# Four groups of nodes on 128 partitions in GIN, with a folded weight product, on-chip weight copies and shared transposes elsewhere

### What does this kernel compute?

```python
# 1. GIN: L = 4 layers, H = 32 hidden channels
for l in range(L):
    S = segment_sum(X[src], dst)
    Z = (1.0 + eps[l]) * X + S
    h = relu(bn(Z @ W1[l].T + b1[l], g1[l], bt1[l]))     # bn: mean and variance over the nodes
    h = relu(bn(h @ W2[l].T + b2[l], g2[l], bt2[l]))
    X = h @ W3[l].T + b3[l]
# 2. edge MLP
h = relu(concat([x[src], x[dst], edge_attr_64]) @ W1.T + b1)
messages = h @ W2.T + b2
agg = segment_sum(messages, dst)
x = relu(concat([x, agg]) @ U1.T + c1) @ U2.T + c2
# 4. interaction
Wij = shifted_softplus(edge_attr_20 @ W_f.T + b_f) * edge_weight
agg = segment_sum((x @ W_in.T + b_in)[dst] * Wij, src)
```

### What was edited?

GIN's nodes are put in four groups of 7, 6, 6 and 6 tiles. Hidden channel c of group g lives on partition 32 g + c, so that the tables have 875 columns and 128 partitions. W2 becomes a block diagonal 128 x 128 matrix, the joined weights likewise, and the 32-column weights are shifted within zeros so that each group's product lands on its own partitions. The two batch norms of a layer join the groups' means and variances by two matmuls with a matrix of group shares. The adjacency product's loop takes four node tiles a turn.

In the edge MLP the attribute weights are loaded once and copied to the tiles by GpSimd, and W2 is multiplied by the lower half of U1 ahead of the last products. In the interaction stage two visits share one transpose of 112 columns and one copy out of PSUM. The arrays that the host lays out follow (tiled or block diagonal copies of the same weights).

```diff
+    GROUPS = range(D // GH)
+    COUNTS = [NT // 4 + (g < NT % 4) for g in GROUPS]
+    FIRST = [sum(COUNTS[:g]) for g in GROUPS]
+    FULL = min(COUNTS)
+    LONG, SHORT = COUNTS[0] * P, FULL * P
+    assert COUNTS == [FULL + 1] + [FULL] * 3
+    HALF = (LONG + 1) // 2
+    SIDES = [(7, 0, HALF), (0, HALF, LONG)]
+    RELUS = [(D, 0, HALF), (D, HALF, SHORT), (GH, SHORT, LONG)]
+    NR = len(RELUS)
...
+    def tile_of(slot):
+
+        return FIRST[slot % 4] + slot // 4
...
+    def at_group(wide, g):
+        return wide[:, 3 * GH - g * GH:3 * GH - g * GH + D]
+
+    def within_group(g, c0, c1):
+
+        return c0, min(c1, COUNTS[g] * P)
...
+        @block.gpsimd
+        def _(eng):
+            eng.memset(blank, 0.0).then_inc(s_zero, 1)
+            eng.memset(w1e, 0.0).then_inc(s_zero, 1)
+            eng.memset(fold, 0.0).then_inc(s_zero, 1)
+            eng.memset(parts[:, :, 3 * GH:YW], 1.0).then_inc(s_ones, 1)
...
             def affine(l, n):
-                for j, c0, cw in PIECES:
-                    eng.wait_ge(s_zb[n], l * NP + j + 1)
-                    ins = eng.bn_stats(stats[:, 6 * j:6 * j + 6], zb[:, c0:c0 + cw])
+                for r, (tall, c0, c1) in enumerate(RELUS):
+                    if r < 2:
+                        eng.wait_ge(s_zb[n], l * 2 + r + 1)
+                    ins = eng.bn_stats(stats[0:tall, 6 * r:6 * r + 6], zb[0:tall, c0:c1])
                 step(ins)
-                eng.bn_aggr(mv, stats.rearrange("p (j f) -> p j f", f=6)).then_inc(s_var[n], 1)
+                step(eng.bn_aggr(mv, stats[:, 0:12].rearrange("p (j f) -> p j f", f=6)))
+                eng.bn_aggr(mv[0:GH, :], stats[0:GH, :].rearrange("p (j f) -> p j f", f=6)).then_inc(s_var[n], 1)
+                eng.wait_ge(s_mean[n], l + 1)
+                eng.tensor_copy(mean, MEAN)
+                step(eng.tensor_tensor(delta, mv[:, 0:1], MEAN, ALU.subtract))
+                eng.scalar_tensor_tensor(within, delta, delta, mv[:, 1:2], ALU.mult, ALU.add).then_inc(s_dev[n], 1)
                 eng.wait_ge(s_sd[n], l + 1)
                 step(eng.reciprocal(scale, sd))
                 step(eng.tensor_tensor(scale, scale, vector(3 * n + 1, l), ALU.mult))
-                step(eng.tensor_tensor(tmp, mv[:, 0:1], scale, ALU.mult))
+                step(eng.tensor_tensor(tmp, mean, scale, ALU.mult))
                 eng.tensor_tensor(shift, vector(3 * n + 2, l), tmp, ALU.subtract).then_inc(s_aff[n], 1)
...
                 for n in range(2):
-                    for j, c0, cw in PIECES:
-                        eng.wait_ge(s_z[n], l * NP + j + 1)
-                        eng.activation(zb[:, c0:c0 + cw], ps[0:GH, j, 0:cw], ACT.Identity,
+                    for side, (b, c0, c1) in enumerate(SIDES):
+                        eng.wait_ge(s_z[n], l * 2 + side + 1)
+                        eng.activation(zb[:, c0:c1], ps[:, b, 0:c1 - c0], ACT.Identity,
                                        bias=vector(3 * n, l)).then_inc(s_zb[n], 1)
-                    eng.wait_ge(s_var[n], l + 1)
-                    eng.activation(sd, mv[:, 1:2], ACT.Sqrt, bias=epsc).then_inc(s_sd[n], 1)
+                    eng.wait_ge(s_both[n], l + 1)
+                    eng.activation(sd, VAR, ACT.Sqrt, bias=epsc).then_inc(s_sd[n], 1)
                     eng.wait_ge(s_aff[n], l + 1)
-                    for j, c0, cw in PIECES:
-                        eng.activation(h[:, c0:c0 + cw], zb[:, c0:c0 + cw], ACT.Relu, bias=shift,
-                                       scale=scale).then_inc(s_h[n], 1)
-            for j in ACT_P:
-                _, c0, cw = PIECES[j]
-                eng.wait_ge(s_x, j + 1)
-                eng.activation(X[:, c0:c0 + cw], ps[:, j, 0:cw], ACT.Identity, bias=b3[:, GL - 1:GL])
+                    for tall, c0, c1 in RELUS:
+                        eng.activation(h[0:tall, c0:c1], zb[0:tall, c0:c1], ACT.Relu, bias=shift[0:tall, :],
+                                       scale=scale[0:tall, :]).then_inc(s_h[n], 1)
...
+            def spread(l, n):
+
+                eng.wait_ge(s_var[n], l + 1)
+                eng.matmul(MEAN, fold, mv[:, 0:1], start=True, stop=True).then_inc(s_mean[n], 1)
+                eng.wait_ge(s_dev[n], l + 1)
+                eng.matmul(VAR, fold, within, start=True, stop=True).then_inc(s_both[n], 1)
...
+                if l == 0:
+                    for b, s0, s1 in halves:
+                        for s in range(s0, s1):
+                            t = tile_of(s)
+                            ins = eng.matmul(ps[0:P, b, (s - s0) * GH:(s - s0 + 1) * GH], T[0][:, t * P:(t + 1) * P], w1,
+                                             start=True, stop=True)
+                        ins.then_inc(s_y, 1)
+                else:
+                    for i in range(FULL + 1):
+                        c1 = (i + 1) * P
+                        eng.wait_ge(s_h[1], (l - 1) * NR + (1 if c1 <= HALF else 2 if c1 <= SHORT else 3))
+                        b, at, tall = i // 4, i % 4 * D, D if i < FULL else GH
+                        ins = eng.matmul(ps[0:P, b, at:at + tall], h[0:tall, i * P:c1], joined[l - 1][0:tall, 0:tall],
                                          start=True, stop=True)
-                    ins.then_inc(s_y, 1)
+                        if i in (3, FULL):
+                            ins.then_inc(s_y, 1)
...
-                tile(0, True, False)
-                with eng.Fori(1, NT - 1) as s:
-                    tile(s, False, False)
-                tile(NT - 1, False, True)
...
+                def four(i, first):
+                    for g in GROUPS:
+                        for j, c0, cw in PIECES:
+                            if isinstance(i, int):
+                                w, m = parts[:, 4 * i + g, 0:YW - 1], adj[:, FIRST[g] + i, c0:c0 + cw]
+                            else:
+                                w = parts[:, bass.ds(i * 4 + g, 1), 0:YW - 1].rearrange("p o c -> p (o c)")
+                                m = adj[:, bass.ds(i + FIRST[g], 1), c0:c0 + cw].rearrange("p o c -> p (o c)")
+                            eng.matmul(ps[0:YW - 1, j, 0:cw], w, m, start=first and g == 0, stop=False, skip_group_check=True)
+
+                four(0, True)
+                with eng.Fori(1, FULL) as i:
+                    four(i, False)
+                for j, c0, cw in PIECES:
+                    eng.matmul(ps[0:YW - 1, j, 0:cw], parts[:, 4 * FULL, 0:YW - 1], adj[:, FULL, c0:c0 + cw],
+                               start=False, stop=True, skip_group_check=True).then_inc(s_sum, 1)
...
-                    eng.matmul(ps[0:GH, j, 0:cw], merge[l], S[0:YW - 1, c0:c0 + cw], start=True, stop=False)
-                    eng.matmul(ps[0:GH, j, 0:cw], w_own, source[:, c0:c0 + cw], start=False, stop=True).then_inc(s_z[0], 1)
-                for j, c0, cw in PIECES:
-                    eng.wait_ge(s_h[0], l * NP + j + 1)
-                    eng.matmul(ps[0:GH, j, 0:cw], w2[:, l * GH:(l + 1) * GH], h[:, c0:c0 + cw],
...
+                for side, (b, c0, c1) in enumerate(SIDES):
+                    if side:
+
+                        eng.wait_ge(s_sa, l * len(ACT_P) + 1)
+                    if l:
+                        eng.matmul(ps[:, b, 0:c1 - c0], joined_e[l - 1], h[:, c0:c1], start=True, stop=False,
+                                   skip_group_check=True)
+                    for g in GROUPS:
+                        d0, d1 = within_group(g, c0, c1)
+                        n0, n1 = FIRST[g] * P + d0, FIRST[g] * P + d1
+                        if l == 0:
+                            eng.matmul(ps[:, b, 0:d1 - d0], at_group(w1e, g), T[0][:, n0:n1], start=g == 0, stop=False,
+                                       skip_group_check=True)
+                        for j in range(n0 // PW, (n1 - 1) // PW + 1):
+                            if j in ACT_P:
+                                eng.wait_ge(s_sa, l * len(ACT_P) + ACT_P.index(j) + 1)
+                            else:
+                                eng.wait_ge(s_sv, l * len(DVE_P) + DVE_P.index(j) + 1)
+                        ins = eng.matmul(ps[:, b, 0:d1 - d0], at_group(merge[l], g), S[0:YW - 1, n0:n1],
+                                         start=False, stop=g == 3, skip_group_check=True)
+                    ins.then_inc(s_z[0], 1)
+                spread(l, 0)
...
+                for side, (b, c0, c1) in enumerate(SIDES):
+                    eng.wait_ge(s_h[0], l * NR + (3 if side else 1))
+                    eng.matmul(ps[:, b, 0:c1 - c0], w2[:, l * D:(l + 1) * D], h[:, c0:c1],
                                start=True, stop=True).then_inc(s_z[1], 1)
-            for j, c0, cw in PIECES:
...
@@ edge_mlp @@
...
-            eng.wait_ge(s_count, 1)
-            eng.dma_start(qw3[FE:128, 0:HELD, :],
-                          a["mlp_w1e"].unsqueeze(1).to_broadcast([FE, HELD, D])).then_inc(s_late, 16)
...
+            def spread(w0, w1):
+
+                eng.tensor_copy(qw3[FE:128, w0:w1, :],
```

(147 more changed lines are left out.)

137 lines of the change are left out of this document (65 added, 72 removed).

### What does the profiler show before the change?

The page is one execution under the profiler, slowest core; times in us unless marked ns, Lnnn a source line. Parts: engine busy times, 40 slices in busy tenths (PEclk is TensorE's granted clock), DMA queues, the critical chain, the costliest instruction groups (busy, mean ns, idle before and its releaser), DMA issues. The chain is left out here.

```text
span 2882.3 us, 48856 instructions
## 1 busy us (share of the span) xinstructions
PE 2450.8 (85%) x9708; PEld 1529.6 (53%) x9709; DVE 1705.2 (59%) x5122; ACT 850.0 (29%) x1992; POOL 1354.8 (47%) x1326
## 2 busy tenths in 40 slices
PE   3577778888798998887999699969986899999997
PEld 1233355443688888874544354435444455555554
DVE  7999911223577777764246625652674666666665
ACT  1233302223122222211111311031103566666663
POOL 2200000000377777761876277537760676666660
PEclk9999977777655555557999899979998555555556
DMA  0000000000444444440111011101113222222220
GB/s 9 3 0 0 0 25 0 0 0 3 120 119 117 118 119 119 117 123 29 16 18 14 6 17 17 12 9 17 17 14 109 67 62 58 58 58 58 57 58 28
DMA packets 199096, 129.09 MB, mean 45 GB/s; under 512 B 137404, under 2 KB 182284, under 8 KB 197891
## 3 DMA queue, kind: packets, MB, share of 16 engines
q0 software_dynamic: 40224, 60.17, 9.9%
q1 hardware_dynamic: 151294, 59.17, 8.3%
q10 hardware_dynamic: 7398, 7.88, 1.0%
HBM read 107.59 MB, written 13.34 MB: 42 GB/s over the span
## 5 line engine op out<-in xcount | busy, mean ns | idle before, releaser
L1600 PE MATMUL ps<-adj,small 125*128 (+1 forms) x3150 | 631.3, 356 | 0.0
L1325 POOL DMA_INDIRECT edge_rows<-pay,small x425 | 513.6, 1209 | 129.3 <-issue 126.5
L1774 POOL DMA_INDIRECT adj<-h_rows,adj x416 | 396.3, 953 | 184.5 <-issue 102.2
L1600 PEld LDWEIGHTS ps<-adj,small 125*128 125x128 bf16 x3150 | 311.3, 99 | 275.0 <-issue 12.5
L1009 POOL DMA_INDIRECT work<-p_rows,small x416 | 396.7, 954 | 127.2 <-issue 107.4
L1178 PE MATMUL ps<-work 128*128 x1024 | 294.9, 441 | 23.5 <-DVE work L1067 20.2
L1945 PEld LDWEIGHTS ps<-adj 128*128 128x128 f32 x928 | 214.8, 321 | 153.9 <-issue 99.9
L987 POOL IOTA small<- 104x2 f32 x1 | 0.1, 133 | 628.1 <-POOLq L103 628.1
L1945 PE MATMUL ps<-adj 128*128 128x125 f32 x928 | 281.1, 456 | 3.1 <-DVE work L1849 2.7
L1935 PE MATMUL ps<-adj 48*128 48x256 f32 x464 | 282.9, 712 | 0.0
L1189 PE MATMUL ps<-small,work 128*128 128x64 f32 x1024 | 248.9, 397 | 36.0 <-issue 35.1
(11 more groups left out here) (315 smaller groups left out, 3221.9 us busy)
## 6 DMA issues: line engine op xcount, KB each, us to landing
work<-dst_all SPq DMA_DIRECT2D x256, 64.0 KB
work<-edge_attr SPq DMA_DIRECT2D x256, 64.0 KB
edge_rows<-pay,small POOLq DMA_INDIRECT x425, 2.7
work<-p_rows,small POOLq DMA_INDIRECT x416
adj<-h_rows,adj POOLq DMA_INDIRECT x416
adj<-adj SPq DMA_DIRECT2D x232, 24.0 KB
pay<-edge_pay SPq DMA_DIRECT2D x106, 46.9 KB
work<-x_kept SPq DMA_DIRECT2D x2, 1562.5 KB, 6.6
```

The lines of the kernel that those rows point to most:

```text
L1325: eng.indirect_dma_start(edge_rows[:, :], bass.IndirectOffsetOnAxis(ap=place[:, k:k + 1], axis=0), pay[:, k * ROW:(k + 1) * ROW], None).th ...
L1600: ins = eng.matmul(ps[:, j, 0:cw], parts[k][:, i * D:(i + 1) * D], cols, start=first and i == 0, stop=last and i == 2, skip_group_check=True)
L1774: eng.indirect_dma_start(gathered[:, at:at + D], None, h_rows[:, :], bass.IndirectOffsetOnAxis(ap=row3_i[:, c, DST_C:DST_C + 1], axis=0)). ...
```

### How fast was the old version?

| what | value |
|---|---|
| median of 3 runs | 2882.61 us |
| the profiled execution, own time / span | 2883.98 us / 2882.3 us |
| TensorE (PE) busy | 2450.8 us, 85% |
| VectorE (DVE) busy | 1705.2 us, 59% |
| ScalarE (ACT) busy | 850.0 us, 29% |
| GpSimd (POOL) busy | 1354.8 us, 47% |
| GIN | about 368 to 706 us of the span |
| edge MLP | about 733 to 1326 us |
| interaction, its visits | about 2254 to 2835 us |

### What happened to the run time?

The kernel now needs 2.3% less time.

The changed kernel takes 2816.45 us (median of 8 runs, 2811.44 to 2820.31); the kernel before takes 2882.43 us (8 runs, 2880.58 to 2884.41). The ratio is 0.9769, 95% interval 0.9759 to 0.978: 66 us less. The profiled execution took 2819.24 us, its span is 2817.5 us.

The account below looks back on a forecast made before the run. Each stage was taken to be bounded differently: GIN by half-clock chains waiting for all nodes, edge MLP by gathers, interaction by TensorE, then GpSimd. 43 + 6 + 33 = 82 us off gave 2801 us, range 2778 to 2832.

Parts of the forecast that it names:

- GIN, forecast 43 us: GIN stage: 19.5 + 20 + 9 - 3, about 46 us off, less 3 us taken back.
- First relu to second relu: GIN, each layer's second batch norm: 5 us off, four times, 20 us in the sum.
- second relu to the next adjacency product: GIN, products that start a layer, 10.70 us before: 6.5 us off, three times, 19.5 us in the sum.
- larger loads and a later clock: GIN: 3 us taken back from about 46 us for larger loads and a later return of the clock.
- The copy out to the first relu: GIN, first batch norms: 3 us off in each of layers 2 to 4, 3 us lost in layer 1.
- The joining of the statistics: GIN, eight batch norms: each gains two matmuls and four small DVE steps in a chain, some 2 us.
- Edge MLP, forecast 6 us: Edge MLP: gathers begin about 5 us earlier, folding W2 and U1 gives 1 us; visits stay fed by 1.25 us gathers.
- The bias's wait: Edge MLP start: DVE waits 8.87 us for a queued bias; with the queue freed, gathers begin about 5 us earlier.
- Interaction, forecast 33 us: Interaction visits: one transpose for two visits saves 40 us; limited by GpSimd, 33 us is taken.
- the transpose's step: Interaction: 0.35 us of a 2.5 us visit; sharing it saves 0.17 us x 232 = 40 us.
- GpSimd is the next limit: Interaction: GpSimd's 416 gathers and issue take 520 of 581 us; its 67.9 us wait for DVE can shrink.
- strongest way to the other side: Interaction: a 1 us TensorE stall per pair loses 116 us; with GIN's clock low, 2910 us; slower given 0.04.

### Why was the prediction right in sign and size, and 15 us too far?

The main cause of the outcome is GIN on 128 partitions: with that part alone the kernel took 2827.94 us for 2882.83, 55 of the 66 us (the traces show 53.6 us of it in GIN itself). Between two adjacency products everything waits for one batch norm after another, and each link there became shorter: the tile products 3.5 us for 10.7, the W2 products 3.3 us for 10.6, the relus 1.7 us for 4.7. This is the mechanism that was forecast. That the sum came within 15 us is in part luck: GIN gave 10.6 us more than forecast and the interaction stage 28 us less.

- GIN, forecast 43 us, measured 53.6. First relu to second relu gained 22.0 us in four layers (forecast 20), second relu to the next adjacency product 20.0 in three (forecast 19.5): right. The sum was too low at its edges. 3 us were taken back for larger loads and a later clock. The stretch up to the first adjacency product did cost 3.4 us more, but on the whole the clock did not come back later: it reached 1.00 some 4.0, 2.8, 6.0 and 4.1 us after the start of the four adjacency products (the last began with 0.7 us at full clock), before the change 5.3, 5.2, 5.0 and 4.9 us after it. That is 16.4 us at half clock for 20.6, about 2 of the 3.2 us that the four products took less; in layer 3 alone it came back later. The chains are not all at half clock either, as the forecast had it: behind an adjacency product the granted clock stayed at 1.00 up to 520.4 us before the change (first batch norm of layer 2, products from 506.9 to 519 us). The copy out to the first relu gained 9.6 us (forecast 9 - 3 = 6: the first layer lost 1.5 us instead of 3, the others gained 3.5 to 3.7 us each), the end of the stage 2.2 us that weren't in the sum.
- The joining of the statistics, forecast at some 2 us a batch norm: run a second time in each of eight, it cost 12 us, so 1.5 us each. Right.
- Why a smaller count of products helps so much: with the products of GIN repeated to the old count, still on 128 partitions, only 21 us came back. The other 32 us of the stage are not count alone. They go with the wide ScalarE and VectorE passes and with a clock that did not come back in the runs of 32-row products: the granted clock was 0.50 through four stretches of 10.6 us in which TensorE was busy all the time, and rose to 0.98 and 1.00 after 4.6 and 5.5 us of 128-row products. How the 32 us divide between the two wasn't separated.
- The clock. Before the change it was 1.00 from 478 to 500 us, where TensorE was busy throughout, and 0.50 from 454.4 to 458.1 us, where it was busy 0.16 us of 3.7. The Trainium skill ("TensorE: Matmul & The Clock Gate", Part 1) says that the clock is set by how busy TensorE has been recently. The trace agrees in these two stretches, and does not in the runs of 32-row products: 10.6 us without a gap stayed at 0.50. Whether the rows or the small size of these products do it wasn't separated.
- Edge MLP, forecast 6 us. The bias's wait fell from 8.87 to 2.22 us, and from VectorE's first work for this stage to the first visit it took 30.2 us for 36.3 (36.2 with GIN changed alone): 6.1 us for a forecast of 5. The layer norm ahead of it took 0.7 us more, so that the visits began 5.4 us sooner behind the end of GIN. The folded product gave 1.3 us for a forecast of 1. The visits themselves stayed at 517 us, as forecast, with gathers at 1.25 us each. Right.
- Interaction, forecast 33 us, measured 5.0: this is the step that failed. The forecast said that "TensorE is never idle before its products", that "a visit takes 2.5 us, of which the transpose's step is 0.35 us", and that GpSimd is the next limit. The first is so, but it made TensorE look like the only bound. VectorE came to almost the same 2.5 us a visit by another sum: 2.22 us and 1.85 us more at every eighth visit, 2.45 us on average. With one of its two one-hot matrices a visit left out, the visits fell from 575.4 to 558.4 us after the change, and only from 580.4 to 578.0 before it; so the change laid bare VectorE, not GpSimd. And the step itself was mis-sized: products start 2.50 us apart with a transpose between them and 2.30 us without (at 2443.70, 2446.00 and 2448.50 us after the change), which makes 0.20 us of the transpose and not 0.35. 232 x 0.20 / 2 is 23 us, not 40; 19.6 us were measured with VectorE relieved. The stall that was named as the strongest way to the other side, 1 us a pair for the wide transpose, did not come: the products waited 0.5 us in all of the stage. (Its 2910 us holds only if 40 of the 116 us lost are won as well and GIN and edge MLP give their 49; with the 116 us alone it would be 2950.)
- From 82 to the trace's 65 us: interaction gave 28 us less than forecast and GIN 10.6 more, the edge MLP with the layer norm ahead of it 1.4 more, the stretch from there to the interaction's visits lost 2.6 us and the end of the kernel gave 1.4 us, neither of them forecast. What lost the 2.6 us wasn't followed. The runs show 66 us.

### What carries over to other kernels?

Where a stage is a chain of full barriers (batch norms over all rows), fill all 128 partitions before anything else: here the products and relus of the chain took 2.8 to 3.2 times less time, and the price was a join of 1.5 us a barrier and 3.4 us once at the start. Before saving work on the engine that is never idle, compute the cycle of each other engine per turn with its own waits and its occasional stalls in it: a busy share of 69% hid a VectorE that was within 3% of being the bound. And take the price of an instruction from the distance of its neighbours' starts with and without it, not from its own slot.

### What was not expected of the hardware?

- Gapless matmuls on 32 rows left the granted clock at 0.50 for 10.6 us (level 1.2 GHz), four times out of four that were looked at; in runs of 128-row products it returned to 1.00 (2.4 GHz) within 5.5 us.
- A VectorE cast of 128 columns (fp32 to bf16) takes 0.23 to 0.30 us, but 0.31 to 0.67 us when it starts 0.55 to 0.90 us after the start of a GpSimd indirect DMA of some 1.2 us: in five traces each of the 193 long casts of the third network ended 0.01 to 0.04 us after that instruction. How many fall so depends on the phase of the two loops, 33 to 37 of 150 in four kernels and 53 in the one whose groups' statistics are not joined; the mean is 298 ns in the changed kernel and 339 ns there, and the stage took 9.7 us longer. The Trainium skill ("GPSIMD Engine Reference", Specifications) says that GpSimd shares its SBUF interfaces with VectorE, with contention for VectorE's 2-port modes or two SBUF inputs. The trace agrees in that the long casts end with the GpSimd instruction; that the shared interface is the cause no run here shows.
- Loading the next eight table words holds VectorE for 1.8 to 1.9 us, as the gap before its first instruction of every eighth visit shows, 0.23 us a visit.
